# No opening products, score tiles in twos, constants on another queue, one retention step on ScalarE, and orders planned anew, in a four-block transformer kernel

## The diff under test

- The opening product of a unit goes. Its first PV product sets the bank (`start`), and the others add.
- In causal units with c below 6, the planner gives the score product of a tile only when both slots can be filled, or when no exponential is outstanding. Elsewhere the rule is as it was, but for the exemption of a unit's last tile.
- The 12 constants are loaded by ScalarE's queue before its first work, not by SyncE's after its fourth load. ScalarE no longer waits for them there; the sigmoid that needs them runs before the retention.
- Loads of the input take eight buffers in place of four for the first eight blocks: the second four use a part of KT that later keys overwrite.
- The retention step `y_mean * gamma - beta` (bw1) moves from GpSimd to ScalarE, with a negated gamma, and the subtraction after it becomes an addition.
- The planner's durations are replaced.

```diff
-C_SWITCH = 0.1
-C_S = 0.24
-C_PV = 0.32
-C_OPEN = 0.12
+C_SWITCH = 0.095
+C_S = 0.216
+C_PV = 0.262
...
-                if mode == "s" or two or full <= 1 or tiles[si]["last"]:
+                if mode == "s" or two or full <= (0 if tiles[si]["L"] == "a" and tiles[si]["c"] < 6 else 1):
...
-                    d = C_PV + (C_SWITCH if mode == "s" else 0) + (C_OPEN if t["first"] else 0)
+                    d = C_PV + (C_SWITCH if mode == "s" else 0)
...
-            job(("E", i), "ACT", 1.05, -2000 + i * 1e-3,
+            job(("E", i), "ACT", 0.997, -2000 + i * 1e-3,
...
-                job(("ue", u), "DVE", 1.0, -2000,
+                job(("ue", u), "DVE", 0.72, -2000,
...
-        job(("xl", "x", t), "SP", 0.08, due, [("ln2", "x", t - 4)] if t >= 4 else [], 524288)
+        job(("xl", "x", t), "SP", 0.08, due, [("ln2", "x", t - 8 if t < 12 else t - 4)] if t >= 8 else [("ln1", "x", t - 4)] if t >= 4 else [], 524288)
...
-            job(("bw1", c, d), "POOL", 0.9, b0 + 0.1 * d,
+            job(("bw1", c, d), "ACT", 0.64, b0 + 0.1 * d,
...
+            if 4 <= t < 8:
+                return KT[:, 8192 + 2048 * s_:8192 + 2048 * (s_ + 1)].bitcast(F32)
...
-                        mm(o[:, 0:260], IDENTB[:], ZERO[:, 0:1].broadcast_to([128, 260]),
-                           start=True, stop=False)
...
-                                         start=False,
+                                         start=c["first"] and kb == 0 and qb == 0 and h == 0,
...
-            s.wait_ge(dCO, 16 * NCO)
+            for dst, name in ((ONES[:], "ONES"), (TRI[:], "TRI"), (SELP[:], "SELP"), (FBQ, "fbq"),
+                              (FBK, "fbk"), (GB1, "gb1"), (GB2, "gb2"), (FS, "fS"), (BETA, "bbeta"),
+                              (GAM, "bgam"), (BET, "bbet"), (GW2[:], "gw2")):
+                s_.dma_start(dst, dr[name][:]).then_inc(dCO, 16)
             s.wait_ge(gZO, 1)
-            s_.activation(LAM[:], BETA, AF.Sigmoid).then_inc(aLM, 1)
...
+                elif k == "bw1":
+                    _, c, d = st
+                    s.wait_ge(vB3, c + 1)
+                    s.wait_ge(vNG, 1)
...
+                    s_.activation(ZW, BM[0], AF.Identity, bias=BET[:, d:d + 1],
+                                  scale=NGAM[:, d:d + 1]).then_inc(aBW, 1)
...
-                    v_.tensor_sub(Z1[d % 2], Z1[d % 2], ZW).then_inc(vA2, 1)
+                    v_.tensor_add(Z1[d % 2], Z1[d % 2], ZW).then_inc(vA2, 1)
...
-                elif k == "bw1":
-                    _, c, d = st
-                    g.wait_ge(vB3, c + 1)
...
-                    g_.tensor_scalar(ZW, BM[0], GAM[:, d:d + 1], BET[:, d:d + 1],
-                                     ALU.mult, ALU.subtract).then_inc(gBW, 1)
...
-                    first[0] += 1
-                    if first[0] == 4:
-                        constants()
```

More of the change, by code:

```diff
@@ L358, in build_plan @@
                               spre=spre, ppre=ppre, end=(u in (63, 127, 191) and m == n - 1)))
-            job(("E", i), "ACT", 1.05, -2000 + i * 1e-3,
+            job(("E", i), "ACT", 0.997, -2000 + i * 1e-3,
                 [("S", i), ("neg", L, p, set_of(L, c // 2))] + ([("PV", i - NRING)] if i >= NRING else []))
             if diag:
-                job(("mk", i), "POOL", 1.05, -2000, [("E", i)])
+                job(("mk", i), "POOL", 1.2, -2000, [("E", i)])
             if m == n - 1:
-                job(("ue", u), "DVE", 1.0, -2000,
+                job(("ue", u), "DVE", 0.72, -2000,
                     [("PV", i)] + ([("C", "", u - 2)] if u >= 2 else []))
-                group(("C", "", u), 2, -500 + pos[(L, p, c)] * 1e-3, [("ue", u)], "DVE", 0.36, each=0.08)
+                group(("C", "", u), 2, -500 + pos[(L, p, c)] * 1e-3, [("ue", u)], "DVE", 0.3, each=0.055)
     def ctx_ready(L, t):
@@ L372, in norm @@
         two = [("ln2", L, t - 2)] if t >= 2 else [("ln2", PREV[L], 14 + t)] if L != "x" else []
-        job(("ln1", L, t), "DVE", 1.65, prio - 0.02, pre + two)
-        job(("rs", L, t), "POOL", 0.3, prio - 1000, [("ln1", L, t)])
-        job(("ln2", L, t), "DVE", 0.88, prio - 0.03,
+        job(("ln1", L, t), "DVE", 1.7, prio - 0.02, pre + two)
+        job(("rs", L, t), "POOL", 0.85, prio - 1000, [("ln1", L, t)])
+        job(("ln2", L, t), "DVE", 1.2 if L in FFN else 0.95, prio - 0.03,
             [("rs", L, t)] + ([("T", L, t - 2)] if t >= 2 else [("T", "x", 14 + t)] if L == "a" else []))
         e = where(("T", L, t))
-        group(("T", L, t), ND, prio, [("ln2", L, t)], e, 1.0 if e == "ACT" else 0.72, each=0.055, step=8)
+        group(("T", L, t), ND, prio, [("ln2", L, t)], e, 1.02 if e == "ACT" else 0.7, each=0.055, step=8)
     for t in range(NT):
         due = pos[("a", 0, t // 2)] - 0.4 + 0.01 * (t % 2)
-        job(("xl", "x", t), "SP", 0.08, due, [("ln2", "x", t - 4)] if t >= 4 else [], 524288)
+        job(("xl", "x", t), "SP", 0.08, due, [("ln2", "x", t - 8 if t < 12 else t - 4)] if t >= 8 else [("ln1", "x", t - 4)] if t >= 4 else [], 524288)
         norm("x", t, due, [("xl", "x", t)])
@@ L403, in guard @@
             ks.append(("sq", L, x, p, cc))
-        group(("N", L, x, p, s), len(ks), prio, ks, "DVE", 0.66)
+        group(("N", L, x, p, s), len(ks), prio, ks, "DVE", 0.7)
     def neg(L, p, s, prio):
@@ L413, in neg @@
                 pre.append(("neg", L, p, 0))
-        job(("neg", L, p, s), "POOL", 1.2, -1500, pre)
+        job(("neg", L, p, s), "POOL", 1.35, -1500, pre)
     def xT(L, c):
@@ L437, in build_plan @@
                 group((x, L, p, cc), ND, d - 0.3 + (0.01 if x == "Q" else 0),
-                      xT(L, cc) + [("w" + x.lower(), L, p, s)], "DVE", 0.72)
+                      xT(L, cc) + [("w" + x.lower(), L, p, s)], "DVE", 0.7,
+                      epre=[("ln2", "x", t) for t in range(4, 8)] if x == "K" and p >= 4 else [])
             for x in "KQ":
@@ L445, in build_plan @@
                   [ev("T", "x", t), ("wv", L, j)], where(("V", L, t, j)),
-                  0.85 if where(("V", L, t, j)) == "ACT" else 0.72)
+                  0.6 if where(("V", L, t, j)) == "ACT" else 0.72)
     usedx = [(x, L, p, cc) for x in "KQ" for p in range(NP) for cc in (0, 1)]
@@ L467, in out_proj @@
             for j in range(2):
-                group(("O", L, t, j), ND, d + 0.01 * j, c + list(w) + got, "DVE", 0.74)
+                group(("O", L, t, j), ND, d + 0.01 * j, c + list(w) + got, "DVE", 0.7)
             job(("xs", L, t), "SP", 0.08, d - 5, [ev("O", L, t, j) for j in range(2)], 524288)
@@ L528, in build_plan @@
                 group(("V", L, t, j), ND + 1, (B - 0.9 if j == 0 else B + 6 * 4 - 3) + 0.01 * t,
-                      [ev("T", prv, t), ("wv", L, j)] + vfree, "DVE", 0.74,
+                      [ev("T", prv, t), ("wv", L, j)] + vfree, "DVE", 0.7,
                       epre=[("vb", L)], hold=[ev("XV", L, t // 4), ("luv", L)])
@@ L558, in build_plan @@
                 for j in range(2):
-                    group(("EO", L, p, j), 1, due + 0.1, [("luo", L), ("lvto", L)] + wofree, "DVE", 0.74,
+                    group(("EO", L, p, j), 1, due + 0.1, [("luo", L), ("lvto", L)] + wofree, "DVE", 0.7,
                           epre=[name])
@@ L567, in build_plan @@
                     pre += [(x, L, p - 2, cc) for cc in range(4)]
-                group(("E" + x, L, p, i), 4, due - 1.5, pre, "DVE", 0.74, epre=[name], each=0.06, step=4)
+                group(("E" + x, L, p, i), 4, due - 1.5, pre, "DVE", 0.7, epre=[name], each=0.06, step=4)
             rawseq.append((name, [ev("E" + x, L, p, i) for i in range(2)]))
@@ L585, in build_plan @@
                 group((x, L, p, cc), ND, d,
-                      xT(L, cc) + [ev("E" + x, L, p, i) for i in range(2)], "DVE", 0.74, epre=ep)
+                      xT(L, cc) + [ev("E" + x, L, p, i) for i in range(2)], "DVE", 0.7, epre=ep)
                 allx.append((x, L, p, cc))
@@ L599, in build_plan @@
     B = UBASE["b"]
+    job(("ngam",), "DVE", 0.1, 20, [ev("V", "a", 8, 0)])
+    job(("lam",), "ACT", 1.5, 0, [lastu("f1", 7)])
     job(("bw", "v"), "POOL", 1.2, B - 9, [lastu("f1", p) for p in range(4)], 4194304)
@@ L607, in build_plan @@
         for d in range(ND):
-            group(("bv", "b", c, d), ND, b0 + 0.1 * d, xT("b", c) + [("bw", "v"), att_end], "DVE", 0.95,
-                  epre=[ev("bq", "b", c, d - 2) if d >= 2 else (ev("bq", "b", c - 1, d + 6) if c else None),
+            group(("bv", "b", c, d), ND, b0 + 0.1 * d, xT("b", c) + [("bw", "v"), att_end], "DVE", 1.28,
+                  epre=[("lam",), ev("bq", "b", c, d - 2) if d >= 2 else (ev("bq", "b", c - 1, d + 6) if c else None),
                         ev("bq", "b", c - 1, d) if c else None])
@@ L615, in build_plan @@
                   epre=[("ba", c - 2, d)] if c >= 2 else [])
-            job(("bw1", c, d), "POOL", 0.9, b0 + 0.1 * d,
+            job(("bw1", c, d), "ACT", 0.64, b0 + 0.1 * d,
                 [("bst3", c), ("ba2", c, d - 1) if d else (("ba2", c - 1, 7) if c else None)])
```

(70 more changed lines are left out.)

3 lines of the change are left out of this document (removed).

## The computation

```python
x = x + attn_a(layernorm(x), ...)   # scores masked to t >= k, softmax, @ v, @ Wo
x = x + ffn(layernorm(x), ...)      # q, k, v, o with low-rank terms; full softmax attention
x = x + attn_b(layernorm(x), ...)
x = x + ffn(layernorm(x), ...)

def attn_b(x, ...):                 # retention
    q, v = x @ Wq.T, x @ Wv.T
    state = scan(v, sigmoid(beta))  # state[t] = lam * state[t-1] + v[t]
    y = q * state
    y = (y - mean(y)) * rsqrt(var(y) + 1e-5) * ln_gamma + ln_beta
    return (y * silu(x @ Wg.T)) @ Wo.T
```

## Where the time went without the edit

| what | value |
|---|---|
| time, median of 3 | 2242.22 us |
| the profiled execution: time / span of its slowest core (core 6) | 2254.89 us / 2253.2 us |
| busy: PE / ACT / DVE / POOL | 92% / 64% / 42% / 28% of the span |
| chain that ended last: PE / ACT / issue / DVE / POOL | 70% / 12% / 7% / 5% / 5% |
| opening products, all three layers | x192, busy 54.8 us, 285 ns each |
| exponentials | x1312, busy 1335.5 us |
| ScalarE's square of 128x512 in the retention | x32, 630 ns each |
| transfer of the last constant (gw2), a piece of the chain | from 15.18 us, 13.41 us long |
| PE busy 0 to 60 / 60 to 150 / 150 to 225 us | 25.84 / 81.52 / 67.45 us |
| PE busy and granted clock, 1300 to 1450 / 1450 to 1500 us | 138.81, 0.89 / 50.00, 0.81 |

### One profiled run, no edit

The page is one execution under the profiler, slowest core; times in us unless marked ns, Lnnn a source line. Parts: engine busy times, 40 slices in busy tenths (PEclk is TensorE's granted clock), DMA queues, the critical chain, the costliest instruction groups (busy, mean ns, idle before and its releaser), DMA issues.

```text
span 2253.2 us, 56458 instructions; the slowest of 8 cores (2229.6 to 2253.2 us)
## 1 busy us (share of the span) xinstructions
PE 2066.2 (92%) x21544; PEld 1011.6 (45%) x21544; DVE 938.3 (42%) x1744; ACT 1432.8 (64%) x1447; POOL 627.7 (28%) x790
## 2 busy tenths in 40 slices
PE   4898999998899999999998998996899999999999
PEld 1444445444444444444554443442444444444444
DVE  3646347543442323332334667765443223332222
ACT  2455566684069956979997222221079956979996
POOL 2556443431031102123111344435031102113111
PEclk9999999999799999999999998887999999999999
DMA  7334325532110003001145333223110001001223
GB/s 143 71 55 97 62 48 150 114 67 80 33 48 12 21 11 84 30 30 48 63 104 113 81 56 113 75 94 108 33 48 21 21 1 48 30 30 49 76 77 113
DMA packets 51299, 144.25 MB, mean 64 GB/s; under 512 B 6240, under 2 KB 12384, under 8 KB 50784
## 3 DMA queue, kind: packets, MB, share of 16 engines
q1 hardware_dynamic: 31536, 109.20, 14.2%
q0 software_dynamic: 19504, 31.46, 9.6%
HBM read 138.55 MB, written 33.55 MB: 76 GB/s over the span
## 4 chain that ended last, share of the span: by engine, by line
PE 70%; ACT 12%; issue 7%; DVE 5%; POOL 5%; DMA 1%; SPq 1%; ACTq 0%; DVEq 0%; POOLq 0%
PE psd L1043 16%; PE psx L1073 14%; ACT MISC L1113 11%; PE psd L989 8%; PE psd L1004 7%; PE psd L1008 6%; PE psd L982 4%; PE psx L989 3%; PE psx L982 2%; PE psx L1004 2%; PE psd L992 1%; PE psx L1008 1%; PE psx L1058 1%; DVE KMX L1222 1%; DVE STT L1297 1%
## 5 line engine op out<-in xcount | busy, mean ns | idle before, releaser
L1113 ACT ACTIVATE MISC<-psd,NEGC 128x1024 bf16<-128x1024 f32 x1312 | 1335.5, 1118 | 424.6 <-POOL NEGC L1450 294.8
L1073 PE MATMUL psx<-VT,MISC 128*128 128x65 bf16 x10368 | 520.1, 195 | 5.6 <-POOL MISC L1457 3.7
L1073 PEld LDWEIGHTS psx<-VT,MISC 128*128 128x128 bf16 x10368 | 400.1, 98 | 215.9 <-issue 210.0
L1043 PE MATMUL psd<-XA,KT 64*128 64x256 bf16 x4096 | 404.0, 274 | 33.4 <-ACT MISC L1113 11.9
L1043 PEld LDWEIGHTS psd<-XA,KT 64*128 64x128 bf16 x4096 | 128.9, 94 | 307.5 <-issue 277.1
L1426 POOL TENSOR_TENSOR MISC<-KT 128x512 bf16<-128x512 bf16 x96 | 100.6, 1048 | 500.0 <-PE psd L992 190.6
L989 PE MATMUL psd<-XB,MISC 128*128 128x512 bf16 x784 | 212.6, 381 | 1.4 <-DVE MISC L1231 1.1
L1282 DVE RECIPROCAL RC<-psx 128x4 f32<-128x4 f32 x192 | 34.7, 181 | 272.1 <-PE psx L1073 271.2
L1043 PE MATMUL psd<-XB,KT 64*128 64x256 bf16 x1152 | 112.4, 275 | 23.2 <-ACT MISC L1113 17.6
L1426 POOL TENSOR_TENSOR MISC<-XA 128x512 bf16<-128x512 bf16 x64 | 66.4, 1039 | 204.9 <-DVE XA L1216 193.4
L1463 POOL TENSOR_TENSOR XB<-XB 128x1024 f32<-128x1024 f32 x32 | 75.4, 2367 | 162.9 <-DMA XB<-Xs 162.8
(11 more groups left out here) (186 smaller groups left out, 2401.2 us busy)
## 6 DMA issues: line engine op xcount, KB each, us to landing
Xs<-XA SPq DMA_DIRECT2D x32, 512.0 KB, 2.8
XB<-Xs SPq DMA_DIRECT2D x32, 512.0 KB, 4.0
MISC<-xin SPq DMA_DIRECT2D x16, 512.0 KB, 5.9
XA<-xin SPq DMA_DIRECT2D x16, 512.0 KB, 5.8
MISC<-fWk SPq DMA_DIRECT2D x16, 512.0 KB, 3.8
MISC<-fWq SPq DMA_DIRECT2D x16, 512.0 KB, 3.5
MISC<-fWo SPq DMA_DIRECT2D x16, 512.0 KB, 3.6
Xs<-XB SPq DMA_DIRECT2D x16, 512.0 KB, 3.0
```

Source lines behind the costliest of these rows:

```text
L1043: ins = mm(pd[:, h * 512 + kb * 256:h * 512 + kb * 256 + 256], ks[64 * h:64 * h + 64, :], q[64 * h:64 * h + 64, :], start=True, stop=True, ...
L1073: ins = mm(o[:, g0:g0 + 65], w, vhead(2 * c["m"] + kb, 2 * p + h), start=False, stop=c["last"] and kb == 1 and qb == 1 and h == 1)
L1113: s_.activation(RING[i % NRING], PSD[P.slot[i]][:], AF.Exp, bias=NEGC[:, nc_:nc_ + 1], scale=ASCALE if L == "a" else 1.0).then_inc(aX, 1)
```

## A guess before measuring

TensorE was taken to bound most of the kernel (busy 92% of the span, 70% of the last chain). The terms 16 + 13 + 8 + 5 + 2 = 44 us gave 2198 us, with a range of 2168 to 2230.

## Timing with the edit

The edit saved 5.9% of the run time.

The changed kernel took 2109.7 us (median), the kernel before 2241.7 us beside it: a ratio of 0.9414, with a 95% interval of 0.9396 to 0.9433. In some executions the cores of a die get a lower TensorE clock and take longer, whatever the kernel, so the ratios here leave these executions out (the median of a run can lie above what its ratio says) and stages are read from core 3, which is in that state in none of the profiles. Differences between kernels are differences of ratios times 2240 us.

What follows compares the result with a forecast made beforehand.

Steps and rivals of the forecast that it cites:

- Opening products: Start of each unit: 192 opening products at 0.12 us are about 23 us of TensorE; some hidden by ScalarE, 16 us counted.
- Retention step: End of retention: TensorE waits 14.5 us once; the step on ScalarE at 0.63 us shortens eight slices, 13 us counted.
- Start: Kernel start: without TensorE's 10.5 us wait for ScalarE's eviction the first projection begins 9 us earlier; 8 us counted.
- Scores in twos: Score tiles: pairs save score/value product switches, at most 0.1 us each on some 80 pairs; 5 us, waits can grow.
- New orders: Planner's changed order of the work: counted as 2 us gain, with either sign possible.
- The rival: Causal layer: new orders and twos leave ScalarE empty, TensorE waits for exponentials, all gains and more are lost, 2255 us.

## Looking back

### Why the prediction was right or wrong

The direction was right, the size not: 44 us were forecast and 131 measured. The main cause is the new orders, with the moved retention step next. With the planner's old durations alone put back, so that the same instructions ran in another order, the kernel lost 60 of the 131 us, where the prediction had counted 2. The other 71 us are all the rest of the change under the old durations, where the prediction had counted 42. Other parts put back alone under the new orders: the retention step as it was cost 51 us, single score tiles 26, the opening products 17. With the 60 that is 154 of 131 us, so the parts overlap. The overlap lies in the retention: on one core (core 3, as for all stages below) its stretch, from the last exponential of f1 to the first of f2, got 43.0 us shorter. 25.4 of them came with the step moved under the old durations, 17.6 by the new durations on top; but under the new durations the old step alone made it 54.9 us longer.

- **Opening products (16 us forecast).** Right by number, in part by luck. A price from the starts in the timeline, 0.12 us for each of 192, and not from the busy time of 54.8 us, was the right step; put back alone they cost 17 us. But on core 3, where this made 18.6 us, only 7.8 were in the causal tiles and 4.1 in the two full layers, which hold two thirds of the openings; most of the rest, 4.7, was in the retention, where no opening stands; a change of the order is what is left as its cause.
- **Retention step (13 us forecast).** The mechanism was right, the term too small. "Eight slices get more than 14.5 us shorter: I count 13" took one wait of TensorE, at the end of the last of four chunks, for all that the step cost. (The price on ScalarE, 0.63 us from a square, came out at 0.81.) Under the old durations the change made the retention's stretch 25.4 us shorter, nearly twice the forecast; the step is nearly all of it that works there, though the other parts shift the order as well. Under the new ones the old step makes the stretch 414.2 us long in place of 359.3, with TensorE waiting 42.3 us for GpSimd's slices, three times. The slices of every chunk were long; that the order of the kernel before had hidden the other waits, at a price elsewhere in the stretch, is argued from there being just one wait of that size. TensorE's clock adds to it: of that core's retention 51.2 us were granted 1.2 GHz before, 23.9 after, and 71.7 with the old step put back; before, 31 of the 51 us lay behind the beginning of the long wait. What the lower clock costs was not taken apart.
- **Start (8 us forecast).** Wrong. "Without that wait the first projection can begin some 9 us earlier" came true: it began at 24.6 us, not at 34.1. But the constants landed later. The last one was sent for at 8.7 us and not at 15.2, and took 30.3 us in place of 13.4, so it landed at some 39 us in place of 28.6; the first norm product waits for all constants, 8.7 us. The first exponential came 1.1 to 4.1 us earlier, by core. The wait moved to the next user of the same transfers. Why they took longer is open: the queue and the number of input loads beside them changed together, and no run puts either back.
- **Scores in twos (5 us forecast).** Right in kind, a fifth of the size. The step was "at most 0.1 us each by the planner's own numbers, on some 80 pairs". The 0.1 us was right: in the trace four score products take 0.32 us from start to start before other products and four more behind them only 0.22, and two 512-wide products that take 0.43 are followed by scores after 0.53. The count failed: a run of scores that goes away saves two such turns, one in and one out. The rule took 74 of 158 runs away in the first causal stretch (up to the 169th exponential), which makes some 15 us. The waits failed too: they were to grow, and TensorE's idle time in that stretch is 13.2 us with scores in twos and 23.1 with single ones. Undone alone the rule costs 26. The Trainium skill, "TensorEngine Tiling (Array Packing)", section "Tiling Modes", says that changing the tiling mode drains TensorE; the trace agrees as far as it goes, with 0.1 us for each change between the 64-row score products and the 128-row products around them.
- **New orders (2 us forecast, "with either sign possible").** This is the step that failed most. All old durations together cost 60 us, those of the attention tiles alone (score product, value product, turn, exponential) 26, those of all other work alone 24. They were put at next to nothing without a reason. But TensorE was the bound and its queue runs in the planned order, so what stands next in that queue decides whether it waits: its idle time from the first exponential to the end (length less PE's busy time) was 160.9 us before, 124.6 with the new kernel planned by the old durations, and 95.8 with the new ones. Its busy time fell as well, by 24.2 us from the old durations to the new, with the same instructions.
- **The rival ("the new orders and the twos leave ScalarE empty").** The wait of score products for exponentials did not grow: 29.5 us before, 23.8 after (the slowest core of each profile).

Why the new durations help is only in part known. That they are nearer to the chip's is not the reason for the tiles: with tile prices as far below the new ones as the old were above, the kernel was another 12 us faster. For the two full layers the records say where the time went. Take the time by which each run of scores starts later than the products before it would need alone (0.032 us for a value product, 0.216 for a 512-wide one), turns and waits together. On core 3 it adds up to 141 us with the old tile prices, 122 with the new and 117 with the low ones, while the two layers took 1173, 1154 and 1146 us. So it makes up all of the first gain and most of the second. Runs of scores that follow straight on value products were 390, 290 and 239. In f1 such a run starts 0.20 us late (median) with the old prices and 0.11 with the others; behind wide products it is 0.1 us with all three. That cheap tiles let the planner put more other products between a unit's value products and the next scores fits this, but why it does is argued, and whether a late start is a turn or a short wait the records don't tell. Why the other durations matter was not taken apart.

TensorE's timeline after, with scores 0.41 us behind the start of eight value products that by themselves take 0.26:

```profile
1009.75 0.42 PE L1077 MATMUL psx<-VT,MISC 128*128 128x65 bf16 x8
1010.16 0.39 PE L1049 MATMUL psd<-XA,KT 64*128 64x256 bf16 x4
1010.49 0.42 PE L1077 MATMUL psx<-VT,MISC 128*128 128x65 bf16 x8
1010.75 0.59 PE L1010 MATMUL psx<-W,XA 128*128 128x512 bf16 x2
```

### What to carry to other kernels

Where the order of each engine's queue is planned ahead, the planner's durations are part of the kernel: treat a change of them as a change of the kernel, price it by the bound engine's idle time in each stage, and try prices on both sides of the traced ones. A slow step in a chain that repeats can cost more than the one wait it still shows (here 25 us in its stretch for a wait of some 15), as the order may have hidden the others at a price elsewhere. A part that is put back alone can also change the order where it doesn't stand, so compare stage by stage. And when a wait for a transfer is taken from one engine, look for the next user of the same transfer before counting the gain.

### What the runs showed of the hardware that had not been expected

- On GpSimd a tensor-scalar operation on 128x512 f32 took 0.76 us as multiply and add, and 2.07 us as multiply and subtract. Between the two runs the scale also came from another small tile (the negated gamma), so the form with its operands is what the runs tell apart.
- ScalarE's step with its scale and bias took 0.81 us here (f32), while its square of the same shape had taken 0.63 us before (bf16).
- DVE's f32 addition of 128x512 in the retention slowed down beside GpSimd's product. Of its 32 executions on core 3 after the change, the 20 with no such product beside them took 0.66 to 0.69 us, the 8 that overlap one for 0.66 us took 1.21, and the 4 with a shorter overlap 0.74 to 0.90. So in the last chunk, where ScalarE's step lets the two run side by side, some 0.5 us of the move's gain are lost again in each slice, by this estimate.
